# A transformer tower on one core: maxima spread by one-column products, and attention's products in another order

**Profiler page.** How to read it: one execution, slowest core, us unless ns; L and a number is a source line. 1 busy time by engine, 2 the same in 40 slices (tenths; PEclk the granted TensorE clock), 3 DMA queues, 4 the chain that set the end, 5 groups by cost and what they waited for, 6 DMA issues and landing times.

```text
span 998.8 us, 21041 instructions
## 1 busy us (share of the span) xinstructions
PE 933.3 (93%) x6247; PEld 635.2 (64%) x6262; DVE 663.6 (66%) x1839; ACT 541.9 (54%) x1067; POOL 489.4 (49%) x779
## 2 busy tenths in 40 slices
PE   4879999999998888889999999998999999999998
PEld 3656666666665555555666666666766667767665
DVE  5868788888887888877888878886434344344331
ACT  1335555555555555544555555555566556655664
POOL 0064545545457888883455554544343433434410
PEclk9989999999999999998999999999999999999999
DMA  3000000000001222210000000000000000000000
GB/s 97 3 1 1 1 0 0 0 0 0 1 1 49 58 63 54 64 33 1 1 1 0 0 0 0 1 1 2 11 17 11 16 16 11 16 15 11 16 11 22
DMA packets 18991, 15.10 MB, mean 15 GB/s; under 512 B 5762, under 2 KB 18946, under 8 KB 18946
## 3 DMA queue, kind: packets, MB, share of 16 engines
q1 hardware_dynamic: 18946, 14.52, 5.2%
HBM read 10.32 MB, written 4.19 MB: 15 GB/s over the span
## 4 chain that ended last, share of the span: by engine, by line
PE 75%; DVE 11%; POOL 7%; issue 5%; DMA 1%; DVEq 0%; ACT 0%; POOLq 0%; SPq 0%
PE bank L1205 12%; PE bank L1027 7%; PE bank L1036 7%; PE bank L1185 7%; PE bank L1028 6%; DVE nmax L723 6%; PE bank L1186 6%; PE bank L1002 6%; PE bank L949 5%; PE bank L1015 4%; PE bank L974 3%; POOL stat L353 2%; PE bank L991 2%; PE bank L1195 2%; PE bank L992 2%
## 5 line engine op out<-in xcount | busy, mean ns | idle before, releaser
L360 POOL TENSOR_TENSOR XN<-XC,stat 128x252 f32<-128x252 f32 x128 | 85.3, 666 | 216.0 <-PE bank L1036 210.9
L723 DVE TENSOR_REDUCE nmax<-bank 128x1 fp32r<-128x512 f32 x256 | 165.0, 686 | 34.6 <-PE bank L1002 29.9
L353 POOL TENSOR_TENSOR stat<-stat,half 128x4 f32<-128x4 f32 x128 | 134.1, 1048 | 91.1 <-DVE stat L641 88.3
L496 ACT ACTIVATE PT<-bank 128x512 f32<-128x512 f32 x256 | 139.5, 595 | 45.9 <-PE bank L1028 45.3
L1036 PE MATMUL bank<-PT,XN 128*64 128x256 f32 x1024 | 138.3, 392 | 0.0
L545 ACT ACTIVATE PT<-bank 128x512 f32<-128x512 f32 x256 | 132.0, 605 | 11.2 <-PE bank L1186 11.1
L468 ACT ACTIVATE OT<-bank 128x256 f32<-128x256 f32 x96 | 36.8, 384 | 183.1 <-PE bank L1036 132.2
L1205 PE MATMUL bank<-PT,W 128*64 128x256 f32 x1024 | 122.8, 382 | 0.0
L446 ACT ACTIVATE X<-bank 128x512 fp32r<-128x512 f32 x128 | 76.3, 596 | 78.7 <-PE bank L949 78.7
L1027 PE MATMUL bank<-QH,X 128*128 128x512 f32 x256 | 116.0, 453 | 0.5 <-ACT Q L489 0.4
L1185 PE MATMUL bank<-X,WH 128*128 128x512 f32 x256 | 107.5, 420 | 0.8 <-ACT K L536 0.8
(11 more groups left out here) (135 smaller groups left out, 1679.7 us busy)
## 6 DMA issues: line engine op xcount, KB each, us to landing
WR<-experts SPq DMA_DIRECT2D x64, 129.0 KB, 2.0
out<-H SPq DMA_DIRECT2D x32, 128.0 KB, 1.7
W<-pack SPq DMA_DIRECT2D x5, 252.5 KB, 4.0
W<-pack SPq DMA_DIRECT2D x1, 251.0 KB, 5.1
W<-pack SPq DMA_DIRECT2D x1, 243.0 KB, 5.7
tk<-tokens SPq DMA_DIRECT2D x1, 64.0 KB, 4.4
route_sb<-route SPq DMA_DIRECT2D x1, 0.2 KB
```

The source lines that it names most:

```text
L353: pl.tensor_tensor(stat[:, par, 3, :], stat[:, par, 2, :], half[:, :], ALU.pow).then_inc(sigma_done, 1)
L496: sc_.activation(PT[:, par, kt, :], bank[4 + kt % 2][:, :], ACT.Exp, scale=SCALE).then_inc(s.e_ready, 1)
L723: v.tensor_reduce(nmax[:, par, t:t + 1], bank[2 + t % 2][:, :], axis=AX, op=ALU.max, negate=True).then_inc(s.max_ready, 1)
```

**Old kernel.**

- time, median of 3 runs: 999.9 us (999.84 to 1001.16)
- the profiled execution's own time: 1000.58 us
- its span, first to last instruction: 998.8 us
- PE busy: 933.3 us (93%)
- DVE busy: 663.6 us (66%)
- ACT busy: 541.9 us (54%)
- POOL busy: 489.4 us (49%)
- granted TensorE clock, mean: 0.993

**Computes.**

```python
h = tok_ref(x, token_W, pe)
h = h + attn0(layernorm(h), Wq, Wk)
h = h + ffn0(layernorm(h), route_id, Wi, bi, Wr, br, Ws, bs, Wo, bo)
h = h + attn1(layernorm(h), Wq, bq, Wk, bk, Wv, bv, Wo, bo)
h = h + ffn1(layernorm(h), Wg, bg, W1, b1, W2, b2)

def attn0(x, Wq, Wk):            # attn1 has biases, a value and an output projection as well
    q = einsum('bnd,ed->bne', x, Wq)
    k = einsum('bnd,ed->bne', x, Wk)
    sim = einsum('bid,bjd->bij', q, k) * d ** (-0.5)
    return einsum('bij,bjd->bid', softmax(sim, axis=-1), x)
```

**Patch.** Three edits, all in the two attention layers.

* `spread_max` uses the single column of `nmax` as the stationary operand, without the broadcast, and writes one row of bank 7. ACT read only that row before, too.
* PE's body has the four calls of `scores_for_max` for i+1 elsewhere: one after the second `scores`, one after the third, two after the fourth. The four calls of `values` then follow each other.
* DVE's body takes the first two maxima before `finish(i-1)` and the other two after it, and has the squares and the sum at its end rather than at its start.

```diff
-                def maxima(i, par):
-                    for t in range(NT):
+                def maxima(i, par, tiles):
+                    for t in tiles:
                         dve.wait_ge(s.s_ps, i * NT + (t + 1))
                         v.tensor_reduce(nmax[:, par, t:t + 1], bank[2 + t % 2][:, :], axis=AX, op=ALU.max,
                                         negate=True).then_inc(s.max_ready, 1)
...
                 low_parts(0, 0)
-                maxima(0, 0)
+                maxima(0, 0, range(NT))
 
                 def body(i, par):
-                    squares_on(s, after, i + 4, par)
-                    sum_on(s, after, i + 5, 1 - par)
                     if has(i + 1):
                         low_parts(i + 1, 1 - par)
+                        maxima(i + 1, 1 - par, range(2))
                     if not known(i) or i >= 1:
                         finish(i - 1, 1 - par)
                     if has(i + 1):
-                        maxima(i + 1, 1 - par)
+                        maxima(i + 1, 1 - par, range(2, NT))
+                    squares_on(s, after, i + 4, par)
+                    sum_on(s, after, i + 5, 1 - par)
...
                     for t in range(NT):
-                        last = mm(bank[7][:, t * P:(t + 1) * P], nmax[:, par, t:t + 1].to_broadcast([P, P]),
+                        last = mm(bank[7][0:1, t * P:(t + 1) * P], nmax[:, par, t:t + 1],
                                   IR[:, :], start=True, stop=True)
                     last.then_inc(s.m_ps, 1)
...
                     scores(i, par, 0)
                     scores(i, par, 1)
+                    if has(i + 1):
+                        scores_for_max(i + 1, 1 - par, 0)
                     if not known(i) or i >= 1:
                         turn_back(s, before, i - 1, 1 - par)
                     scores(i, par, 2)
+                    if has(i + 1):
+                        scores_for_max(i + 1, 1 - par, 1)
                     scores(i, par, 3)
                     if has(i + 1):
-                        scores_for_max(i + 1, 1 - par, 0)
-                        scores_for_max(i + 1, 1 - par, 1)
+                        scores_for_max(i + 1, 1 - par, 2)
+                        scores_for_max(i + 1, 1 - par, 3)
                     if not has(i + 1):
                         pe.wait_ge(s.ql_ready, NSEQ)
                         meanwhile()
-                    values(i, par, lane, 0)
-                    values(i, par, lane, 1)
-                    if has(i + 1):
-                        scores_for_max(i + 1, 1 - par, 2)
-                        scores_for_max(i + 1, 1 - par, 3)
-                    values(i, par, lane, 2)
-                    values(i, par, lane, 3)
+                    for kt in range(NT):
+                        values(i, par, lane, kt)
```

**Forecast.** The attention pass of 7.32 us was taken to bound the kernel, ended by DVE just behind PE. 60 x (7.32 - 6.88) = 26.6 us, plus 1.3 for first and last passes, less 1 at the routed entry: 973 us, range 962 to 988.

**Outcome.** Faster: a run takes 1.8% less time than it did.

The changed kernel takes 982.0 us (median of 4 runs, 981.3 to 985.6) against 1000.3 for the kernel before on the same chip (999.8 to 1001.2). The ratio is 0.982, with a 95% interval of 0.981 to 0.983. The forecast was 973 in a range of 962 to 988: the sign holds and the time lies in the range, but 18 us were gained and not 27.

A forecast was written before the change was run, and what follows sets the result against it.

The forecast's parts named there:

- the cheap product: spread_max, once per attention pass: four products with a one-column operand take 0.25 us less than 0.66.
- the new order: PE and DVE in an attention pass: products for maxima, finish and values rearranged; spread_max to spread_max 7.02 us, 6.77 less 0.25.
- the circle that closes the pass: Sum, POOL's norm, add to H, last maxima: the add ends 0.28 us after POOL, so spread_max at 6.85, not 6.77.
- rival (a): spread_max: the one-column product is not quicker; 982 us, or 988 to 993 if the array is re-tiled; chance 0.17.
- Rival (b): POOL's norm in attention passes longer than 3.97 us, 4.5 as in the routed stage; 1003 us, halfway 988; chance 0.12.
- (c): spread_max: one-column products fall to unrounded f32 pace, 0.22 us each; 8 us slower, 1008 us; chance 0.06.
- the bf16 row: Trace row behind the spread_max estimate: four bf16 products streaming 128 columns have their last result at 0.40 us.
- The new wait: PE's fourth product for maxima waits for max 1 and holds the whole values queue some 0.25 us per pass.
- Register work in the loop adds a little; I take 6.88: Attention passes: loop register work raises the period from 6.85 to 6.88 us.
- the granted clock should stay: Attention stages: PE's longest idle time in a pass falls, so the clock stays at the 2.4 GHz level, 0.99.
- The entry of the routed stage: Between the attention layers: one norm starts later in the last pass; bounds 0 and 3.97 us, taken as 1.
- The first passes: The first pass of each attention layer: the same work, about 0.4 us saved in each of the two.

The follow-up runs named there:

- e1: The kernel before with only the one-column product for spread_max, PE's and DVE's orders unchanged; 983.2 us.
- e7: The changed kernel with POOL's 32 passes written out instead of a loop over the middle 20; 972.2 us.
- e6: The changed kernel with spread_max's stationary operand broadcast to 64 columns instead of one, writing 64 rows of the result; 981.5 us, one run.
- e8: e3 with the second product for maxima moved ahead of the scores of key tile 2, straight behind the turning back; 940.0 us.
- e3: The changed kernel with squares and sum back at the head of DVE's body, index one higher, so POOL gets each sum one pass earlier; 965.7 us.
- e5: e3 with all four maxima after the finish on DVE, as in the kernel before; PE's new order and the one-column product stay; 1022.5 us.
- e2: The changed kernel with spread_max's broadcast 128-column operand put back, the new orders kept; 985.8 us.
- e4: The changed kernel with POOL scaling one sequence before centring the next in the attention stages; 969.9 us.

**Why the prediction was right, and where its size was off.**

- **The number.** The path was right: the sign, the cheap product, the new order and the circle that closes the pass. The hit of the range is in part luck. 982.0 lies outside the 965 to 980 that the forecast claimed by itself, and on the 982 of rival (a), whose cause e1 refutes; the range held because it took in the rivals. Rival (b), a longer norm, came nearer: with the measured terms its sum gives 1.39 + 4.08 + 0.28 + 1.26 = 7.01, the pass shown. But the norm is longer by the work of POOL's loop (e7), not by a crowding of DVE and POOL.
- **The one-column product.** Forecast 0.25 off 0.66 us; measured 0.26 (0.40 for the four). Rivals (a) and (c) fall. The choice to argue from the bf16 row was right, and so was the reading that the load, not the streamed columns, paced L1015: e6 halves the columns, streams as many as before, and the four products already gain 0.20 of the 0.26. The rows of the result fall with the columns, but the quick bf16 products of the earlier trace rows have a 128-column operand and so 128 such rows as well, so the rows are not the cause. No change-over cost shows for the one column: the next work starts 0.23 us after the group does, four spacings of 0.06.
- **The new order.** From spread_max, with the 0.25 off, forecast against measured: first product for maxima 2.13 and 2.11, second 3.26 and 3.24, maximum 1 at 3.69 and 3.67, values 4.86 and 4.85, the add to H 5.08 and 5.06. The new wait was foreseen; the forecast had it hold the values for some 0.25, the comparison with e8 gives 0.37. The values in a row are in the trace as one group of 16.
- **The circle through POOL.** It was in the forecast, with its mechanism and its 0.28 us, and the last four passes of a layer, written out on every engine, have the forecast's 6.85. The Trainium skill ("SBUF — State Buffer", Who interferes with whom) says that a VectorE instruction with two inputs in SBUF contends with a GpSimd instruction that reads SBUF, and that the order of issue decides which of the two blocks. The traces agree: the add, always the later one here, ends 0.28 us after POOL's last step in the changed kernel and in e7, and takes its plain 0.43 where POOL is idle (e3).
- **The step that failed** is "Register work in the loop adds a little; I take 6.88". Against the 6.85 it adds 0.15 on average and not 0.03: 0.09 in POOL's loop (e7), 0.06 in DVE's. In the loop POOL starts 1.39 us after spread_max and not 1.34, and its norm takes 4.08 and not 3.97. On a circle that returns through POOL the loop work of both engines is paid in every pass. The kernel before pays less, 0.07: its passes in the loop take 7.34 on average, its last ones 7.27. That it pays at all stood in the prediction's rows, where the pass laid out takes 7.27 and the mean is 7.32. My 3.97 came from the earlier trace rows, a norm at a change of stage, where no loop runs. The 60 periods brought 19.8 us in place of 26.6: 6.8 of the miss.
- **What the forecast left out** is DVE's order at the entry of the mixture. The squares and the sum moved to the end of the pass stand, in the last pass, ahead of the mixture's first gate, and the gate's product comes 0.8 us later (8.06 after the last spread_max, before 7.24), and 1.1 later than in e1, e3 and e8, which have the cheap product too (6.98). In the profiled run PE then runs at the lower clock for some microseconds; "the granted clock should stay" was wrong there. The tail grew by 4.2 us where the forecast had it 0.25 shorter: 4.5 of the miss in the profiled run, and by their times less in the others. In e1, e3, e5 and e8, where the sum stands at the head, the tail is 315.8.
- **The rest.** The entry of the routed stage cost 1.3, where the forecast had 1 for the later norm less 0.25 for the shorter product. The first passes gave 0.6 in all, not 0.8. With these the parts add up in the profiled run: 6.8 + 4.5 + 0.5 + 0.2 = 12.0 us, and the forecast's 27 less the 15.0 by which the span fell is 12.0.
- **What the forecast read past.** It saw that POOL merely waits for the values in the kernel before, and that the lower index makes it start when the sum lands. It priced the consequence, 6.85 against 6.77, and did not ask whether the index could stay. Keeping it (e3) gains another 16 us, and one product placed earlier (e8) 26 more.

**What to carry to other kernels.**

When two edits shorten the same chain, look for the next circle that closes the loop, and price it from a row taken inside the loop, register work included. Moving a step to the other end of a loop body changes which iteration it serves; follow the engine that it feeds, and also what stands behind it in the last pass. A stationary operand that repeats one column can be loaded narrow where one row of the result is read: here that one line was worth 17 us.

**What the runs showed of the hardware beyond that.**

- The listed duration of a weight load has a large fixed part: 81 ns with one column, 134 with 64, 188 with 128 (the prediction's estimate was 1 ns and 107 ns for one and 128). The pace of products that stream 128 columns is another thing: at 64 columns the four take 0.46 us and at one 0.40, against 0.66 at 128.
- The same late gate, 8.06 us behind the last spread_max and with the same idle times on PE (0.92 and 0.77 us), was followed by the lower clock in the profile of the changed kernel and not in that of e7. Here are e7's rows of the same place on PE's timeline:

```profile
662.30 0.38 PE L1170 MATMUL bank<-IB,MK 128*128 128x128 bf16 x4 [0.92 <-DVE MK L843]
663.46 0.47 PE L1186 MATMUL bank<-X,WH 128*128 128x512 f32 x1 [0.77 <-ACT K L537]
```

  And its window of 8 us, with columns as above:

```profile
662.24:670.24 8.00, 6.38 (x40) 4.74 (x42) 4.25 (x24) 6.48 (x11) 3.44 (x6) 1.00 0.00 0
```

  Five profiles have the late gate. In e6's the clock stays as well (1.00 from 670.80 to 678.80), in those of e2 and e4 it falls (0.67 from 675.20 to 683.20, 0.63 from 657.20 to 665.20). The idle time alone does not tell them apart: PE stands 0.61 us ahead of the gate in e2 and 0.92 in e7. What does tell them apart is open. The late gate by itself costs 1.2 us (the tails of e6 and e7, 317.0, against 315.8 where the sum stands at the head); the remaining 3.4 of the profiled run went with the clock.
